# GpSimd's second probability product of a head step waits for VectorE's first bias of the next scores

## The diff under test

GpSimd's product of b = 1 in step N now also waits until VectorE has written the first bias (b = 0) of step N + 1. The last step has no such wait. The semaphore `s_bias` counts two biases a step, so 2N + 3 is the first of step N + 1. Nothing is computed in another way, and no engine's own order changes.

```diff
             def softmax_norm(N, par, b):
 
                 pool.wait_ge(s_recip, 2 * N + b + 1)
+                if b == 1 and not (isinstance(N, int) and N == LAST):
+                    pool.wait_ge(s_bias, 2 * N + 3)
                 pm = Pm[par][:, b]
                 nc.gpsimd.tensor_tensor(pm, pm, prec[par][:, b, :].unsqueeze(2).broadcast_to([P, 2, SEQ]),
                                         ALU.mult).then_inc(s_norm, 1)
```

## The program it belongs to

```python
x = x + tanh(g_xattn[0]) * _L0_xattn_ref(_layernorm(x), ctx, ...)   # one head, 128 wide
x = x + tanh(g_ffn[0])   * _L0_ffn_ref(_layernorm(x), ...)          # 32 experts, top 8
x = x + tanh(g_xattn[1]) * _L1_xattn_ref(_layernorm(x), ctx, ...)
x = x + tanh(g_ffn[1])   * _L1_ffn_ref(_layernorm(x), ...)          # 704 wide, ternary

def _L1_xattn_ref(hidden, enc, Wq, Wk, Wv, Wo, gq, gk):             # H = 16, D = 128
    q = rmsnorm((hidden @ Wq).reshape(B, Sq, H, D), gq)
    k = rmsnorm((enc @ Wk).reshape(B, Skv, H, D), gk)
    v = (enc @ Wv).reshape(B, Skv, H, D)
    attn = softmax(einsum('bqhd,bkhd->bhqk', q, k) / sqrt(D))
    return einsum('bhqk,bkhd->bqhd', attn, v).reshape(B, Sq, H * D) @ Wo
```

## Baseline

| | before |
|---|---|
| median of 3 runs | 594.97 us (594.93 to 597.96) |
| the profiled execution's time | 596.7 us |
| its span | 594.9 us |
| mean granted TensorE clock | 0.988 |
| PE busy | 564.7 us (95%) |
| DVE busy | 452.1 us (76%) |
| ACT busy | 316.9 us (53%) |
| POOL busy | 312.1 us (52%) |
| chain that ended last, share of PE | 90% |

### Profiler output for the unedited kernel

How to read it: one execution, slowest core, us unless ns; L and a number is a source line. 1 busy time by engine, 2 the same in 40 slices (tenths; PEclk the granted TensorE clock), 3 DMA queues, 4 the chain that set the end, 5 groups by cost and what they waited for, 6 DMA issues and landing times.

```text
span 594.9 us, 10188 instructions
## 1 busy us (share of the span) xinstructions
PE 564.7 (95%) x3116; PEld 475.5 (80%) x3116; DVE 452.1 (76%) x897; ACT 316.9 (53%) x694; POOL 312.1 (52%) x307
## 2 busy tenths in 40 slices
PE   6999999999999999986999999999999999888996
PEld 3798788888888888875888888878888888777885
DVE  3877587888778887667788888888888888955544
ACT  3856434334343343355666666766666777563432
POOL 4444365766656755215556666656677777630000
PEclk9997999999999999999899999999999999999998
DMA  7700322121121210000122222111111111110002
GB/s 226 289 2 1 86 101 79 62 88 53 61 85 56 88 53 0 0 10 18 37 81 79 79 79 79 62 33 54 54 53 53 53 46 44 36 37 19 0 1 71
DMA packets 24853, 35.82 MB, mean 60 GB/s; under 512 B 3100, under 2 KB 20060, under 8 KB 24572
## 3 DMA queue, kind: packets, MB, share of 16 engines
q1 hardware_dynamic: 24828, 35.51, 18.3%
HBM read 25.93 MB, written 1.18 MB: 46 GB/s over the span
## 4 chain that ended last, share of the span: by engine, by line
PE 90%; DVE 3%; ACT 3%; issue 2%; DMA 1%; POOL 1%; SPq 0%; DVEq 0%; ACTq 0%
PE bank L276 25%; PE bank L277 25%; PE bank L278 24%; PE bank L1381 5%; PE bank L1355 2%; PE bank L1338 2%; PE bank L1177 1%; PE bank L1311 1%; PE bank L1205 1%; PE bank L1317 1%; ACT kraw L600 1%; PE bank L1183 1%; DMA ctxT<-in_ctxT 1%; PE bank L1231 1%; ACT A L608 0%
## 5 line engine op out<-in xcount | busy, mean ns | idle before, releaser
L717 ACT ACTIVATE Pm<-bank,nbias,qsc 128x256 f32<-128x256 f32 x128 | 72.5, 585 | 59.1 <-DVE nbias L1043 59.1
L529 POOL TENSOR_TENSOR Pm<-Pm,prec 128x512 f32<-128x512 f32 x64 | 66.7, 1042 | 53.3 <-DVE prec L1048 53.3
L655 ACT ACTIVATE hidhi<-hid 128x512 fp32r<-128x512 f32 x48 | 30.3, 632 | 117.4 <-DVE hid L959 98.1
L464 POOL TENSOR_TENSOR wlo<-wraw,whi 128x768 fp32r<-128x768 f32 x24 | 44.1, 1840 | 71.9 <-ACT whi L661 71.9
L955 DVE TENSOR_TENSOR act<-act,CE 128x512 f32<-128x512 f32 x48 | 65.2, 1358 | 18.1 <-ACT act L649 18.1
L276 PE MATMUL bank<-XThi,wlo 128*128 128x512 f32 x192 | 75.0, 390 | 0.0
L278 PE MATMUL bank<-XTlo,whi 128*128 128x512 f32 x192 | 74.7, 389 | 0.0
L277 PE MATMUL bank<-XThi,whi 128*128 128x512 f32 x192 | 74.7, 389 | 0.0
L1039 DVE TENSOR_REDUCE smax<-bank 128x2 f32<-128x512 f32 x64 | 43.7, 682 | 11.4 <-PE bank L278 11.4
L523 POOL TENSOR_TENSOR qsc<-qss,mhalf 128x4 f32<-128x4 f32 x32 | 32.3, 1010 | 36.9 <-DVE qss L1035 36.9
L476 POOL TENSOR_TENSOR ksq<-kraw 128x512 f32 (+1 forms) x32 | 44.2, 1381 | 14.2 <-DVE kss L839 9.5
(11 more groups left out here) (192 smaller groups left out, 1667.9 us busy)
## 6 DMA issues: line engine op xcount, KB each, us to landing
wraw<-in_moe SPq DMA_DIRECT2D x24, 384.0 KB, 3.0
wqraw<-in_wq SPq DMA_DIRECT2D x32, 128.0 KB, 2.1
phhi<-PHhi SPq DMA_DIRECT2D x32, 128.0 KB, 2.0
phlo<-PHlo SPq DMA_DIRECT2D x32, 128.0 KB, 2.1
CE<-combine SPq DMA_DIRECT2D x7, 512.0 KB
wo<-in_wo SPq DMA_DIRECT2D x1, 2048.0 KB, 13.7
wff<-in_wff SPq DMA_DIRECT2D x10, 192.0 KB, 2.6
x<-in_x SPq DMA_DIRECT2D x2, 512.0 KB, 5.9
```

Of the source, the lines that this page charges most:

```text
L464: nc.gpsimd.tensor_tensor(wlo[t][:], wraw[t][:], f32(whi[t][:]), ALU.subtract).then_inc(w_lo, 1)
L529: nc.gpsimd.tensor_tensor(pm, pm, prec[par][:, b, :].unsqueeze(2).broadcast_to([P, 2, SEQ]), ALU.mult).then_inc(s_norm, 1)
L717: act_(Pm[par][:, b, i, :], bank[4 + b][:, tile_cols(i, SEQ)], ACT.Exp, bias=nbias[:, b, i:i + 1], scale=qsc[par][:, 2 * b + i:2 * b + i + ...
```

## Expected

The prediction took TensorE as nearly the only limit in the head steps. Plain steps gain 3.8 us and turning steps pay 1.8 us, so -2.0 us, from 595.0 to 593.0 us, range 590.5 to 595.6 us.

## Measured

Faster: a run takes 1.2% less time than it did.

| | before | after |
|---|---|---|
| median of 4 runs each, taken together | 596.47 us (594.93 to 598.40) | 589.40 us (588.39 to 590.05) |
| ratio | | 0.9878, 95% interval 0.9837 to 0.9920 |
| span of the profiled execution | 594.9 us | 588.2 us |
| plain head step | 7.78 us | 7.40 us |

The change makes the kernel 1.2% faster. The length of a head step is read here from the start of one step's scores on TensorE to the start of the next. From the scores of step 1 to the last transposes of the probabilities the stage took 252.88 us before and 245.00 us after, 7.88 us less. Steps 2 to 12 and 16 to 28, 24 in all, gave 8.88 us, 0.37 us each; the other steps cost 1.00 us net.

A forecast was written before the change was run, and what follows sets the result against it.

The forecast's parts named there:

- bias and product collide: Plain head step: VectorE's first bias takes 0.66 instead of 0.16 us beside GpSimd's second product; removing this gives VectorE 0.50 us.
- TensorE can gain only its idle time: Plain head steps: TensorE idles 1.30 us over eight steps, so gains 0.16 us in each of some 24, 3.8 us.
- the plain step hung on olo: Plain head step: TensorE's gap ahead of the probabilities' transposes waits for VectorE's olo, behind the first bias; olo comes 0.50 us earlier.
- the two turning steps pay 0.9 us each: Two steps turning a new layer norm: late product delays the reciprocal root, VectorE slips 1.0 us, TensorE 0.9 us twice, 1.8 us.
- the ceiling of 3.8 us: Some 24 plain head steps: the most TensorE can gain, its gap of 0.16 us in each.
- The chance of 0.24 for faster: Whole kernel: chance given to faster by over 0.5%, against 0.69 for within 0.5% and 0.07 for slower.

## Review

### Why the prediction was right in its mechanism and wrong in its size

**The cause of the gain, outright.** VectorE's first bias of a step, 0.16 us of work with two tensor operands in SBUF, cannot run beside GpSimd's probability product, which reads SBUF too; it ended with the product and so took 0.5 to 0.7 us. That stall closed a loop from one bias to the next: exponentials and query parts on ScalarE, low parts and the queries' sums of squares on VectorE, query scale on GpSimd (6.75 us so far), then the product (1.04 us), with which the next bias ends. It made 7.78 us a step, longer than the 7.40 us that TensorE needs for its own work. The new wait turns the order round, the product leaves the loop, and TensorE sets the step: 0.37 us less in each of 24 steps, 8.9 us, against 1.0 us net lost in the others. The collision is shown by runs; the loop is read from the trace, and the runs below bear it out. The kernel went from 596.5 to 589.4 us (ratio 0.9878, 0.9837 to 0.9920). The Trainium skill has the rule under "SBUF — State Buffer", section "Who interferes with whom": a VectorE instruction with two SBUF inputs contends with a GpSimd instruction that reads SBUF and not with one that only writes. The traces agree: the bias took 0.55 us beside a product that was made for nothing, 0.16 us beside a memset, and no stall when the bias was made with one tensor operand (two instructions, 0.34 us in all).

**That bias and product collide, and that the wait takes it away: right.** Three runs isolate it. With a useless product put back at the old place, the gain was gone (597.9 us). With a memset there the bias kept its 0.16 us (592.1 us; by its trace the rest is the product's later start). With no wait at all and the bias made from one tensor operand, the kernel took 589.1 us, as with the change.

**That TensorE can gain only its idle time, 0.16 us a step, 3.8 us in all: wrong, and this is the step that failed.** I took the idle time from the busy column, 62.00 less 60.70 us over eight steps. A query matmul is shown with 0.39 us, but the next one starts 0.23 us after it: the shown ends overlap, and the column covers up to 0.16 us of a real stop. The kernel before has these rows:

```profile
301.73 0.39 PE L277 MATMUL bank<-XThi,wqhi 128*128 128x512 f32 x1
301.96 0.39 PE L278 MATMUL bank<-XTlo,wqhi 128*128 128x512 f32 x1
302.54 1.09 PE L1381 MATMUL bank<-ident,Pm 128*128 128x128 f32 x8 [0.19 <-issue]
```

Measured from start to start, less those 0.23 us, the gap ahead of the transposes was 0.27 to 0.35 us in the first half's plain steps before (here 302.54 - 301.96 - 0.23 = 0.35 us, where the row shows 0.19 us). The transposes took about 0.05 us more before than after as well, and the step shrank by 0.37 us in its steady part. The term was 8.9 us instead of 3.8 us. With the right term the sum would have been 595.0 - 8.9 + 1.8 = 587.9 us, or 589.4 us from the 596.5 us that is the median of all four runs of the kernel before. That this meets the measured time is in part luck, as the other steps cost 1.0 us net in the trace and not 1.8 us. The Trainium skill warns of this under "Perfetto Trace Analysis", section "Identifying the Most-Contended Engine": matmul busy time is not a good measure of how close a kernel is to roofline, because pipelined instructions look smaller in the trace. The traces here agree that the column is no measure of headroom: 61.67 us of busy time in 62 us, with olo ahead of the bias, and 62.00 us, with the change, stood beside 417 and 437 matmuls. In one thing they differ: here a matmul looks longer (0.39 us) than its pace (0.23 us), so the column hides idle time.

**That the plain step hung on olo, which the transposes wait for: wrong as the cause.** olo is the low half of the weighted context, which VectorE makes behind the first bias. The wait stood there: in the step shown olo ended at 302.27 us, 0.27 us before the transposes began, though the row itself names only "issue". But with olo taken ahead of the bias, the gap vanished and the kernel did not move (1.0004, 0.9983 to 1.0025; step 7.78 us). Since the loop fed itself without TensorE, TensorE's surplus had to show up as a wait somewhere, and when it was removed there it turned up around the transposes of the queries' squares, 0.21 us ahead of them and 0.16 us behind. With olo ahead and the bias made from one tensor operand as well, the step fell to 7.65 us and not to the 7.40 us that I then expected (594.1 us): that order has a limit of its own, which by its trace goes through TensorE and which no run isolates.

**That the two turning steps pay 0.9 us each: the mechanism right, the size somewhat too large.** These are steps 14 and 30, where the layer norm's reciprocal root stands behind the delayed product. VectorE did wait 0.89 us for it; the two steps grew by 0.76 and 0.54 us, 1.30 us instead of 1.8 us. With the wait left out in the two steps ahead of them, 0.93 us came back in the trace (587.8 us, not told apart from 589.4 us by the times).

**The range** of 590.5 to 595.6 us rested on the ceiling of 3.8 us. The chance of 0.24 for faster was too low because that ceiling was taken as proven by a column that cannot prove it.

### What to carry to other kernels

An engine's headroom is read from start to start of its instructions, or from how many of them fit into a stretch, and not from the busy column where instructions overlap. When each step shows a small wait on the busiest engine, follow the chain from one instance of the late instruction to the next: if it comes back to itself in exactly the step's length without passing the busy engine, that loop is likely the limit, and the wait is only where the surplus shows; taking the wait away alone, as here, is the test. A tiny VectorE instruction that again and again ends together with a GpSimd one points to a collision, and a useless instruction put in the same place tests it. Here it could be removed by order or by giving the instruction one tensor operand instead of two, and the second did as well as the first (589.1 and 589.4 us) without moving the product.

### What the runs showed of the hardware that I had not expected

- The collision is chosen by the operands. Beside the same GpSimd product, a bias with two SBUF tensors ended within 0.03 us of the product's end (after 0.38 to 0.83 us), the two with one tensor and a scalar operand took 0.34 us together, and olo (one operand in PSUM, one in SBUF) kept its 0.68 us.
- It is not only the probability product that does it. In the second half's steps after the change, VectorE's second bias takes 0.82 to 0.87 us instead of 0.16 us, beside GpSimd's weight split of 1.00 us; there it cost nothing, since the steps stayed at 7.40 us.
- A wait of GpSimd on its own memset put 0.24 us between the memset's end and the next product's start.
